# An order of their own, on every engine, for the last rounds of a two-layer graph network

### What does this kernel compute?

```python
# layer one, for each graph
fp = x @ fc_w.T + fc_b
l = (fp @ q_w.T + q_b) + (fp @ k_w.T + k_b).T + (1 - adj) * -1e9
x1 = softmax(leaky_relu(l)) @ fp + x
# layer two, for each graph and each of 8 heads of 32 columns
q, k, v = x1 @ Wq.T + bq, x1 @ Wk.T + bk, x1 @ Wv.T + bv
logits = q @ k.T / sqrt(32) + log(clip(adj, 1e-8))
o = softmax(logits) @ v
out = layer_norm(x1 + o @ Wo.T + bo) * gamma + beta
```

### What does the change do?

The loop over rounds ends with t = 33, and every engine then runs a written-out list, `leave()`. On PE, key block 1 of the last group moves ahead of `shifted_scores(T-2, 0)`, `values(T-2, 1)` ahead of `scores(T-2, 1)`, and query block 1 ahead of `project_out(T-3, 1)`. At the very end `attend(T-1, 1)` is issued before `project_out(T-1, 0)`. The masks of the last group's pair 0, before all four on POOL, are shared between DVE and POOL as those of pair 1 already were. `leave()` of SP has the last load and the stores; those of ACT, DVE and POOL, cut here to the end, follow PE's order.

```diff
+TRAILING_USES = [
+    [("Q1", T - 2), ("K1", T - 1), ("Q1", T - 1)],
+    [("Q0", T - 2), ("AG1", T - 1), ("V0", T - 2), ("V1", T - 2), ("K0", T - 1), ("Q0", T - 1), ("V0", T - 1), ("V1", T - 1)],
+]
-        SLOTS = range(1, T + 6)
+        SLOTS = range(1, T + 2)
@@ PE: attend, project_out
-                if is_last(k) and p == 1:
-                    pe.wait_ge(last_masked, R // 2)
-                    pe.wait_ge(probs_ready, R * m + R // 2)
+                if is_last(k):
+                    pe.wait_ge(last_masked, R // 2 * (p + 1))
+                    pe.wait_ge(probs_ready, R * nth(k, 0) + R // 2 * (p + 1))
...
-                    keep_busy(16, f_ps[WHERE["V1"][0]])
+                    keep_busy(8, f_ps[WHERE["V1"][0]])
@@ PE: the whole list
+            def leave():
+                project_out(Group(T - 4), 1)
+                project(Group(T - 2), "Q", wq, 0)
+                transpose_shifts(Group(T - 3), 1)
+                project(Group(T - 2), "Q", wq, 1)
+                shifted_scores(Group(T - 3), 1)
+                attend(Group(T - 3), 0)
+                aggregate(Group(T - 1), 1)
+                scores(Group(T - 2), 0)
+                values(Group(T - 2), 0)
+                project_out(Group(T - 3), 0)
+                transpose_shifts(Group(T - 2), 0)
+                project(Group(T - 1), "K", wk, 1)
+                shifted_scores(Group(T - 2), 0)
+                attend(Group(T - 3), 1)
+                values(Group(T - 2), 1)
+                scores(Group(T - 2), 1)
+                project(Group(T - 1), "K", wk, 0)
+                project(Group(T - 1), "Q", wq, 1)
+                project_out(Group(T - 3), 1)
+                transpose_shifts(Group(T - 2), 1)
+                project(Group(T - 1), "Q", wq, 0)
+                shifted_scores(Group(T - 2), 1)
+                attend(Group(T - 2), 0)
+                scores(Group(T - 1), 0)
+                values(Group(T - 1), 0)
+                project_out(Group(T - 2), 0)
+                transpose_shifts(Group(T - 1), 0)
+                shifted_scores(Group(T - 1), 0)
+                attend(Group(T - 2), 1)
+                scores(Group(T - 1), 1)
+                values(Group(T - 1), 1)
+                project_out(Group(T - 2), 1)
+                transpose_shifts(Group(T - 1), 1)
+                shifted_scores(Group(T - 1), 1)
+                attend(Group(T - 1), 0)
+                attend(Group(T - 1), 1)
+                project_out(Group(T - 1), 0)
+                project_out(Group(T - 1), 1)
@@ ACT
             def upper_OT(k, p):
                 act.wait_ge(OT_ready, nth(k, p) + 1)
+                at_least(act, y_filled, nth(k, p))
...
+                upper_OT(Group(T - 1), 0)
+                add_out_bias(Group(T - 1), 1)
+                log_of_sums(Group(T - 1), 1)
+                invert_sums(Group(T - 1), 1)
+                upper_OT(Group(T - 1), 1)
+                inverse_deviation(Group(T - 1), 0)
+                inverse_deviation(Group(T - 1), 1)
@@ DVE
             def normalise(k, p):
                 dve.wait_ge(rinv_ready, nth(k, p) + 1)
+                if is_last(k):
+                    dve.wait_ge(OT_split, nth(k, p))
...
+                clip_adj(Group(T - 1))
+                mask_last(0, 3)
...
+                spread_shiftsT(Group(T - 1), 1)
+                mask_last(0, 1)
+                scale_rows(Group(T - 2), 1)
+                mask_last(1, 1)
+                mask_last(1, 3)
+                normalise(Group(T - 1), 0)
+                lower_OT(Group(T - 1), 0)
+                normalise(Group(T - 1), 1)
+                mean_variance(Group(T - 1), 0)
+                lower_OT(Group(T - 1), 1)
+                scale_rows(Group(T - 1), 0)
+                mean_variance(Group(T - 1), 1)
+                scale_rows(Group(T - 1), 1)
@@ POOL
+                mask_probs(Group(T - 1), 0, 2)
+                mask_probs(Group(T - 1), 0, 0)
+                add_beta(Group(T - 2), 0)
+                apply_gamma(Group(T - 2), 1)
+                mask_probs(Group(T - 1), 1, 0)
+                mask_probs(Group(T - 1), 1, 2)
+                add_beta(Group(T - 2), 1)
+                apply_gamma(Group(T - 1), 0)
...
```

More of the change, by code:

```diff
@@ L190, in before @@
             t = k.n + lag
+            if (name, k.n) in TRAILING_USES[b]:
+                place = TRAILING_USES[b].index((name, k.n))
+                if place > 0:
+                    other, n = TRAILING_USES[b][place - 1]
+                    return other, Group(n)
+                t = SLOTS.stop
             while t >= 0:
@@ L258, in store @@
                 sp.dma_start(out_g[k.n, p], out_sb[p][:, :, :]).then_inc(out_stored[p], 16)
+            def leave():
+                load_adjT(Group(T - 1))
+                store(Group(T - 4), 1)
+                store(Group(T - 3), 0)
+                store(Group(T - 3), 1)
+                store(Group(T - 2), 0)
+                store(Group(T - 2), 1)
+                store(Group(T - 1), 0)
+                store(Group(T - 1), 1)
             def iteration(t):
@@ L285, in _ @@
                 iteration(t)
+            leave()
             for p in range(PAIRS):
@@ L344, in aggregate @@
                 bank = fill(f"AG{c}", u)
-                if c == 0:
-                    pe.wait_ge(drained["ET"], u.n + 1)
+                pe.wait_ge(drained["ET"], u.n + 1)
                 for g in range(G):
@@ L367, in values @@
                 bank = fill(f"V{p}", k)
+                pe.wait_ge(x1T_split, C * (k.n + 1))
+                if k.n == 0:
+                    pe.wait_ge(first_lo, 2)
+                    pe.wait_ge(weights_split, 5)
                 for s in range(S):
@@ L609, in copy_v @@
                 bank = bank_of(f"V{p}", k)
+                at_least(act, attended, nth(k, p) - 1)
                 has_drained(fn(V[:, S * p:S * (p + 1), :], bank[:, :], ACT.Copy), f"V{p}")
@@ L632, in inverse_deviation, with leave @@
                 fn(rstd[:, :], log_var[:, :], ACT.Exp, scale=-0.5).then_inc(rstd_ready, 1)
+            def leave():
+                inverse_deviation(Group(T - 4), 1)
+                copy_q(Group(T - 2), 0)
+                copy_q(Group(T - 2), 1)
+                for r in range(R):
+                    exp_scores(Group(T - 3), 1, r)
+                log_of_sums(Group(T - 3), 0)
+                invert_sums(Group(T - 3), 0)
+                upper_x1T(Group(T - 1))
+                upper_OT(Group(T - 3), 0)
+                copy_v(Group(T - 2), 0)
+                add_out_bias(Group(T - 2), 1)
+                inverse_deviation(Group(T - 3), 0)
+                add_out_bias(Group(T - 2), 0)
+                copy_k(Group(T - 1), 1)
+                for r in range(R):
+                    exp_scores(Group(T - 2), 0, r)
+                log_of_sums(Group(T - 3), 1)
+                invert_sums(Group(T - 3), 1)
+                copy_v(Group(T - 2), 1)
+                upper_OT(Group(T - 3), 1)
+                copy_k(Group(T - 1), 0)
+                inverse_deviation(Group(T - 3), 1)
+                copy_q(Group(T - 1), 0)
+                copy_q(Group(T - 1), 1)
+                for r in range(R):
+                    exp_scores(Group(T - 2), 1, r)
+                log_of_sums(Group(T - 2), 0)
+                invert_sums(Group(T - 2), 0)
+                upper_OT(Group(T - 2), 0)
+                add_out_bias(Group(T - 1), 0)
+                inverse_deviation(Group(T - 2), 0)
+                copy_v(Group(T - 1), 0)
+                for r in range(R):
+                    exp_scores(Group(T - 1), 0, r)
+                log_of_sums(Group(T - 2), 1)
+                invert_sums(Group(T - 2), 1)
+                upper_OT(Group(T - 2), 1)
+                inverse_deviation(Group(T - 2), 1)
+                for r in range(R):
+                    exp_scores(Group(T - 1), 1, r)
+                log_of_sums(Group(T - 1), 0)
+                invert_sums(Group(T - 1), 0)
+                copy_v(Group(T - 1), 1)
+                upper_OT(Group(T - 1), 0)
[5 more added lines that the diff above has]
+                inverse_deviation(Group(T - 1), 1)
@@ L765, in leaky_relu @@
             def leaky_relu(u):
+                dve.wait_ge(drained["kb"], u.n + 1)
                 v.scalar_tensor_tensor(leaky[:, :, :], logit[:, :, :], SLOPE, logit[:, :, :],
@@ L821, in mask_last @@
             def mask_last(p, r):
-                if r == 1:
-                    dve.wait_ge(clip_ready, T)
+                dve.wait_ge(clip_ready, T)
                 dve.wait_ge(exp_ready, R * (PAIRS * (T - 1) + p) + r + 1)
@@ L860, in scale_rows, with leave @@
                 last.then_inc(scaled_ready, 1)
+            def leave():
+                split_shifts(Group(T - 3), 1)
+                mean_variance(Group(T - 4), 1)
+                spread_shiftsT(Group(T - 3), 1)
+                scale_rows(Group(T - 4), 1)
+                make_x1T(Group(T - 1), 1)
+                normalise(Group(T - 3), 0)
```

(78 more changed lines are left out.)

### What does the profiler show before the change?

How to read it: one execution, slowest core, us unless ns; L and a number is a source line. 1 busy time by engine, 2 the same in 40 slices (tenths; PEclk the granted TensorE clock), 3 DMA queues, 4 the chain that set the end, 5 groups by cost and what they waited for, 6 DMA issues and landing times.

```text
span 926.2 us, 33132 instructions
## 1 busy us (share of the span) xinstructions
PE 888.4 (96%) x14262; PEld 801.3 (87%) x14262; DVE 691.8 (75%) x1395; ACT 610.8 (66%) x1321; POOL 689.1 (74%) x548
## 2 busy tenths in 40 slices
PE   8689999999999999999999999999999999999875
PEld 7579999889999988999999899999989999988765
DVE  4467788778777876877787787778878777885564
ACT  4447776666777666677767667776766677766541
POOL 2257777888877788887777879777787877767653
PEclk9899999999999999999999999999999999999998
DMA  5111221212222121122112122211221222001101
GB/s 194 35 47 59 60 69 49 70 43 64 70 61 70 47 71 47 59 71 65 64 48 70 48 59 71 70 59 56 62 51 56 70 70 59 27 23 36 37 24 35
DMA packets 33409, 54.30 MB, mean 59 GB/s; under 512 B 2928, under 2 KB 20848, under 8 KB 33264
## 3 DMA queue, kind: packets, MB, share of 16 engines
q1 hardware_dynamic: 33264, 52.19, 18.3%
HBM read 35.40 MB, written 16.78 MB: 56 GB/s over the span
## 4 chain that ended last, share of the span: by engine, by line
PE 92%; DVE 4%; ACT 2%; DMA 1%; issue 1%; SPq 0%; POOL 0%; DVEq 0%; POOLq 0%
PE f_ps L297 40%; PE a_ps L461 9%; PE s_ps L387 7%; PE o_ps L434 7%; PE s_ps L406 6%; PE f_ps L350 6%; PE a_ps L437 6%; PE s_ps L400 3%; PE a_ps L454 3%; PE f_ps L339 1%; PE f_ps L332 1%; DMA rows<-in_row_vectors 1%; DVE neg_max L793 1%; ACT probs L616 1%; PE s_ps L393 1%; DVE OT_lo L818 1%
## 5 line engine op out<-in xcount | busy, mean ns | idle before, releaser
L997 POOL TENSOR_TENSOR probs<-probs,adj_clip 128x512 f32<-128x512 f32 x254 | 338.0, 1347 | 104.4 <-ACT probs L616 104.4
L786 DVE SCALAR_TENSOR_TENSOR x1T<-f_ps,cols,xT_in 128x512 f32<-128x512 f32 x64 | 48.1, 751 | 159.5 <-PE f_ps L350 159.4
L793 DVE TENSOR_REDUCE neg_max<-s_ps 128x4 f32<-128x512 f32 x256 | 163.3, 679 | 2.0 <-PE s_ps L387 2.0
L616 ACT ACTIVATE probs<-s_ps 128x512 f32<-128x512 f32 x256 | 132.2, 603 | 31.7 <-PE s_ps L406 28.5
L434 PE MATMUL o_ps<-probs,V 128*32 128x128 f32 x2048 | 105.1, 277 | 0.0
L437 PE MATMUL a_ps<-probs,ones 128*32 128x128 f32 x2048 | 103.5, 274 | 0.0
L1009 POOL TENSOR_TENSOR out_gamma<-scaled,rows 128x512 f32<-128x512 f32 x63 | 85.0, 1349 | 23.4 <-DVE scaled L858 23.4
L976 POOL TENSOR_TENSOR xT_lo<-xT_in,xT_hi 128x512 fp32r<-128x512 f32 x62 | 79.9, 1308 | 17.4 <-ACT xT_hi L564 17.4
L818 DVE TENSOR_TENSOR OT_lo<-OT,OT_hi 128x512 fp32r<-128x512 f32 x64 | 87.7, 1371 | 1.4 <-ACT OT_hi L596 1.4
L981 POOL TENSOR_TENSOR atten<-exp,rinv 128x512 f32<-128x512 f32 x32 | 33.4, 1042 | 72.2 <-DVE rinv L779 72.2
L297 PE MATMUL f_ps<-fcw_hi,xT_hi 128*128 128x258 f32 x256 | 80.1, 313 | 7.2 <-POOL xT_lo L976 5.3
(11 more groups left out here) (131 smaller groups left out, 2648.4 us busy)
## 6 DMA issues: line engine op xcount, KB each, us to landing
xT_in<-in_xT SPq DMA_DIRECT2D x32, 512.0 KB, 3.7
out<-out_sb SPq DMA_DIRECT2D x63, 256.0 KB, 2.2
adj_in<-in_adj SPq DMA_DIRECT2D x32, 256.0 KB, 2.8
adjT_in<-in_adjT SPq DMA_DIRECT2D x32, 256.0 KB, 3.2
w_in<-in_wT SPq DMA_DIRECT2D x1, 1024.0 KB, 8.2
fcw_nat<-in_fc_w SPq DMA_DIRECT2D x1, 256.0 KB, 3.1
fcw_in<-in_fc_wT SPq DMA_DIRECT2D x1, 256.0 KB, 4.2
rows<-in_row_vectors SPq DMA_DIRECT2D x1, 256.0 KB, 9.8
```

The source lines that it names most:

```text
L616: fn(probs[p][:, r, :, :, :], s_ps[r][:, :], ACT.Exp).then_inc(exp_ready, 1)
L793: v.tensor_reduce(neg_max[:, r, :], s_ps[r][:, :].rearrange("p (j n) -> p j n", j=S * C), AX_X, ALU.max, negate=True).then_inc(max_ready, 1)
L997: g_.tensor_tensor(probs[p][:, r, :, :, :], probs[p][:, r, :, :, :], adj_clip[:, S * p:S * (p + 1), :].unsqueeze(2).to_broadcast([P, S, C, ...
```

### How long did it take before?

| | |
|---|---|
| median of 3 runs | 931.57 us |
| profiled execution: its own time / span of its trace | 927.98 / 926.2 us |
| busy share PE, PEld, DVE, ACT, POOL | 96%, 87%, 75%, 66%, 74% |
| chain that ended last, by engine | PE 92%, DVE 4%, ACT 2%, DMA 1%, issue 1% |

### What happened to the run time?

Faster: a run takes 1.3% less time than it did.

The changed kernel took 919.77 us, the median of four runs (919.05 to 921.57), against 932.3 us before (931.12 to 933.13): a ratio of 0.9869, 95% interval 0.985 to 0.9889.

A forecast was written before the change was run, and what follows sets the result against it. PE is busy almost without a break up to round 33, so only gaps of the last 83 us can change: 1.3 us (round 34) plus 4.9 us (end) make 6.2 us, so 925.4 us, 922.8 to 929.0 in 8 of 10 cases.

The forecast's parts named there:

- the end: Last group: attending pair 1 before projecting pair 0 starts it 5.9 us earlier; lowered clock and shared buffer take 1.0 back: 4.9 gained.
- the filled gap: Round 34: a key block of 1.39 us fills PE's wait for DVE before `shifted_scores(T-2, 0)`; 1.3 us gained.
- the last mask: POOL's last mask for `attend(T-1, 1)`, ending at 906.01, was to let that attend start near 906.1 instead of 912.05.
- The shared masks: Masks of the last group's pair 0 moved to DVE fall into its idle time and change nothing.
- The way to the other side: DVE and POOL slow each other, delivering last two groups' maxima and masks late; PE's clock falls, all given back: end at 933 us.

### Why the forecast had the direction right and half the size

The change made the kernel 12.5 us faster (932.3 to 919.8 us); the forecast was 6.2 us. The main cause is the new order of the last group, where pair 1 is attended before pair 0 is projected: with the end alone put back the kernel took 926.7 us, 6.9 us more, and in the traces 5.4 us more between the shifted scores of the last pair and its attend. The second, which the forecast had at 1.3 us, is the order of rounds 34 and 35: with it alone put back the kernel took 925.6 us, 5.8 us more. The two add up to 12.7 us; worked out from the ratios to the kernel before, whose intervals reach 2 to 3 us to either side, they are 6.4 and 4.9 us. About 1 us of the second is the filled gap. The greater part goes with the clock of PE, which fell again in that run (0.82 and 0.83 from 885 to 895 us, 0.69 to 0.84 from 900 to 915 us).

From forecast to measurement the sum runs as follows: 6.2 us forecast; 1.2 us more at the end (6.1 instead of 4.9); 0.3 us less in the filled gap (1.0 instead of 1.3); 1.6 us for a clock that no longer falls, less 0.1 us behind it; 0.3 us that the changed kernel was ahead before its changed code began. These give the 8.9 us between the two profiled executions. The last 3.6 us are the two medians, which lie further apart than the profiled executions.

**The filled gap, forecast 1.3 us.** This held. A key block of six products now runs at 858.88, while DVE spreads the shifts, and the time from the start of the last rounds (round 34) to the shifted scores of the last group's pair 0 shrank from 42.54 to 41.57 us, 1.0 us.

**The end, forecast 5.9 us less 1.0 us.** The first number held, in part by luck, and the second did not. From the last pair's shifted scores to attending it went from 12.88 to 6.74 us, 6.1 us, and from there to the end the two kernels take 14.15 and 14.13 us. Nothing was given back: the forecast expected that attend at a lowered clock and a wait for the projection, whose buffer pair 1 shares, would cost 1.0 us, but the clock was at 1.00 and the projection took 1.38 us instead of 2.93 us. What held attend back was not the last mask, as the forecast had it (POOL ended it at 902.62), but the copy of V on ACT, now behind a logarithm and an exponential. It ended at 901.75, and five filler products, 1.38 us together, stood between it and attend at 903.17. So the fillers themselves are on the path here: attend could have begun 0.5 us earlier by its masks, an estimate that takes the clock to stay at 1.00.

**The sum had no term for a clock that stays up, and this step failed.** The forecast read a lowered clock in the trace of before, in the one projection that it moved out of the way, and beyond that used it only as a cost that the change might add. It was a cost that the change took away. In the profiled executions, the shifted scores of the last group's pair 0 and the attend behind them took 4.97 us before, with the clock at 0.71 from 885 to 890 us, and 3.40 us after, at 1.00: 1.6 us. Beyond that, the forecast took a sum read from one profiled execution (927.98 us, mean clock 0.992) off the median of others, and these others had more to lose. Of 30 further executions of the kernel before, 25 had a mean clock of 0.983 to 0.988 and a median of 931.85 us, and only five had 0.990 or more, with a median of 929.93 us; all four of the changed kernel had 0.995. The two groups are 1.9 us apart, which is about half of the 3.6 us by which the medians part more than the profiled executions do. The other half is not shown to be the clock of the tail: the five with the better clock still took 2 us more than the profiled one, at 927.98 us. What can be part of it is the start of the program, where the clock rises sooner or later: the same 18 products took 2.5 us in the profiled execution of the changed kernel and 4.2 us in that of the kernel with the end put back, and its last rounds began 1.7 us later. No trace of the other executions of before is on record, so this stays open.

That a lost clock in the tail is a term of its own is shown by dummy products alone: 30 filler products in waits of PE in rounds 35 and 36, with nothing moved, took the kernel before from 931.2 to 927.85 us (ratio 0.994 to 0.9978). Nine filler products in the gaps of round 34 took it from 931.84 to 930.69 us, and the kernel with rounds 34 and 35 put back from 925.6 to 922.85 us, the last with intervals that overlap.

The Trainium skill's page "TensorE: Matmul & The Clock Gate", in its part on the clock gate, says that the gate knows two rates, 1.2 and 2.4 GHz, and that what watches the engine is not tied to the start of the kernel, so that the place of a change varies between runs. The runs agree: in the run that filled only the gap of round 34 in the kernel before, a stretch of 5 us stood at 0.50 of full clock, one program had mean clocks from 0.983 to 0.992, and the first projections of the program changed to the full clock at 9.8 us in the trace of the changed kernel and at 14.7 us in that with the end put back. A clock between 0.50 and 1.00 in a row here can be read as a mixture of the two.

**The shared masks, forecast nothing.** Nothing by themselves: with the four masks of pair 0 back on POOL, two executions took 919.29 and 920.04 us at a mean clock of 0.995, as the changed kernel does; two took 922.2 to 922.3 us at 0.991.

**The way to the other side** (DVE and POOL late, everything given back) did not come. One mask on DVE did enter the chain, 1.37 us ahead of a normalising, but the reciprocal of the sums it waited for was ready only 0.3 us before the mask ended.

What stays open is why the changed kernel keeps its clock. The waits right ahead of the fall are not the reason by themselves: PE waits for 0.90, 0.73 and 1.64 us before the shifted scores of the last group's pair 0 in the kernel before, where the clock then falls, and for 0.92, 0.76 and 1.64 us in the changed kernel, where it does not. Nor does the order of PE settle it: with only the four masks back on POOL, PE's order was that of the changed kernel, and the clock fell in the one of its four executions that has a trace. Filler brought back a part each time, 1.2 to 3.3 us, and no run told which of the moved blocks does the rest.

### What carries over to other kernels?

Where two items are left at the end of a pipeline, start what the last result depends on first (here the attention of the last pair) and let the independent work (the projection of the pair before) fill its waits; that was worth 5.4 us in the traces and 6.9 us by the medians. Before a sum from a trace is taken from a median, compare the profiled execution with the median and its mean clock: when it is faster, other executions lose something that the trace shows little of. Compare two traces from the start of the first round that was changed, since what lies ahead of it differed here by up to 2.5 us between executions. Filler products in the waits of a thinning tail are a cheap test of what the clock costs there.

### What did the runs show of the hardware?

The clock of PE fell to half in a tail where no single wait of PE was longer than 1.7 us before it fell (waits of 0.90, 0.73 and 1.64 us from 881 to 886 us), and did not fall in the changed kernel behind waits of the same lengths. Executions of one program differ in it: 0.983 to 0.992 in the mean clock, and 927.62 to 934.76 us in time, of which the clock need not be all. Twelve filler products that ended 2.5 us before the projection of pair 0 did not prevent the fall within it (0.77 from 905 to 910 us).

The rise to the full clock at the start of the program moved by 5 us between executions: the products of the first projections are 0.21 us apart at first and 0.12 us apart from 9.8 us on in the trace of the changed kernel, and only from 14.7 us on in that with the end put back.

A mask on DVE took twice as long while POOL ran one too, in most cases: 1.37 and 1.42 us beside one, 0.68 us alone, but 0.73 us for one that began at 899.09, though POOL began a mask at 899.21. From the timeline of DVE in the changed kernel, the first beside a mask on POOL (888.20 to 891.18), the second while POOL idles:

```profile
888.65 1.37 DVE L947 TENSOR_TENSOR probs<-probs,adj_clip 128x512 f32<-128x512 f32 x1 [2.35 <-ACT probs L683]
...
896.29 0.68 DVE L947 TENSOR_TENSOR probs<-probs,adj_clip 128x512 f32<-128x512 f32 x1
```
